# Decoder block in FP32 on one core: the next pair's transposes and gate groups ahead of the output projection, the softmax division behind the attention matmul

## The chip, the cores and the metric

The kernel runs on one core of one Trainium2 chip. The metric is the device time of one execution in microseconds (us); three executions of the kernel before took 867.24, 868.22 and 869.09 us. The measurement can tell a change of about 0.2% (1.7 us) from none.

Names used throughout: the tensor engine (PE in the profile), the vector engine (DVE), the scalar engine (ACT), GpSimd (POOL) and the queue that issues the DMAs (SP). Each works through its own list of instructions in order, and they meet only at semaphores.

## The reference

Sixteen sequences of 256 rows by 512 columns in float32 pass through three residual blocks. What matters of it:

```python
def attn(x, Wr, Wf, Wc, Wo, ln_scale):            # a gated linear recurrence along the rows
    r, f, c = silu(x @ Wr), sigmoid(x @ Wf), silu(x @ Wc)
    h = scan over rows of (f, c): h[t] = f[t] * h[t-1] + (1 - f[t]) * c[t]
    return r * rmsnorm(h, ln_scale) @ Wo
def xattn(input1, input2, ...):                   # attention from ctx to the rows
    theta = theta_w input2;  phi = phi_w input1;  g = g_w input1
    p = softmax(theta^T phi, axis=-1)
    t_x = p g;  h = relu(layernorm over both axes(t_x) * ln_gamma + ln_beta)
    return out_w h + input2
def ffn(x, weight, ...):                          # rows normalised, times a ternary matrix
    return (layernorm(x) * gamma + beta) @ ternary(weight).T + bias
x = x + attn(layernorm(x), ...)
x = x + xattn(layernorm(x), ctx, ...)
x = x + ffn(layernorm(x), ...)
```

## The kernel before

Every float32 product is made of three matmuls on values split into a high part and a low part (high x high, high x low, low x high). The scalar engine writes the high part, the vector engine the low part (`*_hi`, `*_lo`).

Two sequences make a pair, and there are eight pairs. Pair i goes through a front part (the recurrence) and a back part (cross attention and feed-forward), and the two are woven: one **step** of the loop does the front of pair i and the back of pair i-1. A step is `back(i, 0)`, `back(i, 1)` and then `mix_out(i)` on the tensor engine with `finish` on the others. `back(i, b)` handles sequence n = 2i + b - 2, so a step has two **halves**. Steps 1 to 7 follow a prologue for pair 0; two halves without front work follow at the end.

The front of a pair. `transpose_x` (L914) turns the normalised rows with the identity into four PSUM banks `XT` (the three gate banks Z0, Z1, Z2 and W4); `xt_high` and `xt_low` split them. Then come 12 **gate groups**, in the order of `GROUPS` (L62): F0, C0, F1, C1, F2, C2, F3, C3, R0, R1, R2, R3. A group is 4 chunks of 3 matmuls into bank Z[turn % 3], so a group may begin only when the group three turns earlier has been read out of its bank: F by a tanh on the scalar engine (`tf_done`), C and R by a multiplication on the vector engine after the tanh (`c_done`, `r_done`). A tree of products over rows (`up*`, `top*`, `down*`, `even*`) makes the scan out of F and C on the vector engine and GpSimd; R times the scan goes to `mix_out` (L970), which multiplies by Wo, first for rows q = 0, 1, then for q = 2, 3.

The back of a sequence. `projections` (L1007) makes g, phi and theta, `scores` four tiles of scores, `softmax` row maxima (vector engine, L1414) and exponentials with row sums (scalar engine, L774). `row_norm` (L1418) inverts the sums and `row_scale` (L1422) divides the four probability tiles, on the vector engine. `turn_prob` (L1057) transposes them, `attend` multiplies with g, `t_mean`, `t_second`, `t_var`, `t_norm` normalise over the whole tile, `attn_out` projects, `residual_2` (L1485) adds. `stats_c` (L1498) centres the rows and multiplies by the feed-forward gamma on the vector engine, `turn_z` transposes, `z_high` and `z_low` split, `feed` (L1108, L1113) multiplies with the ternary matrix.

The order of everything is written out by hand. `FILLS` is a table of how many gate chunks the tensor engine does at eleven places of a half: entry 0 ahead of the projections, 9 between phi and theta, 1 ahead of the scores, 2 ahead of `turn_prob`, 3 ahead of `attend`, then ahead of `mean_over`, `second_over`, `attn_out`, the second g projection, `feed` and the end. The first half of a step does 32 chunks (F0 to C3), the second 16 (R0 to R3). The last two halves have `keep_warm` matmuls in their place, whose results nobody reads.

At a step's start the vector engine takes the statistics of the pair after (`stats_x`, `shift_x`, L1219 to L1236) and only then does `gate_c(i, 0)` (L1248).

## Time and profile before

| | |
|---|---|
| three timed runs, median | 868.22 us (867.24 to 869.09) |
| the profiled execution: its time, its span | 865.07 us, 863.0 us |
| tensor engine busy | 752.2 us, 87% of the span |
| vector engine busy | 691.3 us, 80% |
| scalar engine busy | 424.5 us, 49% |
| GpSimd busy | 402.9 us, 47% |
| mean granted clock of the tensor engine | 0.975 of 2.4 GHz |
| one step (785.69 - 82.60, over seven steps) | 100.44 us |

The profile shows one execution. Start and length of each instruction are given in us from the start of the span, and behind an instruction that had to wait, in brackets, how long its engine stood idle and what released it. Two engines are close to full, so what ends a step changes from place to place, and shares of the span say little. The rows have to be read by place.

### The profile page before, as it was taken

To read this page: it belongs to the slowest core of one execution; us is meant where nothing else is said; L and a number is where in the kernel's file an instruction comes from. 1 tells how busy PE (TensorE), PEld (TensorE's weight loads), DVE (VectorE), ACT (ScalarE), POOL (GpSimd) and SP (SyncE) were. 2 spreads that over 40 slices of the span, in tenths; PEclk is the share of its full clock that TensorE was granted. 3 is DMA by queue.
4 is the path that set the end of the run, shared out by engine and by line. 5 is a ranking of instruction groups with operands and counts; after the bars stand their busy time and mean duration, and the time that the engine had idled before them with its cause. 6 is when DMAs were issued, how large, how long until landed. Compare 5 with 4: busy or idle time off the path is not lost.

```text
span 863.0 us, 11505 instructions
## 1 busy us (share of the span) xinstructions
PE 752.2 (87%) x3392; PEld 578.8 (67%) x3392; DVE 691.3 (80%) x1391; ACT 424.5 (49%) x843; POOL 402.9 (47%) x494
## 2 busy tenths in 40 slices
PE   2976999799987999879997999879998799979986
PEld 2854777477764876557774777648766587747774
DVE  4886779887899779887798878996798957987774
ACT  4552665256634566336652566345563375424451
POOL 0266236652647317562366526473175623565131
PEclk9998999999999999989999999999999999998999
DMA  7602201130101302012011301013020100111010
GB/s 221 194 17 58 50 25 49 50 73 0 50 23 49 73 0 73 24 49 49 24 49 48 73 0 50 23 49 73 0 73 24 49 1 26 49 49 25 0 50 24
DMA packets 15478, 40.65 MB, mean 47 GB/s; under 512 B 3680, under 2 KB 4192, under 8 KB 15456
## 3 DMA queue, kind: packets, MB, share of 16 engines
q1 hardware_dynamic: 13808, 40.38, 17.6%
q10 hardware_dynamic: 1648, 0.01, 0.1%
q8 instruction: 10, 0.16, 0.1%
q14 instruction: 12, 0.10, 0.0%
HBM read 31.99 MB, written 8.39 MB: 47 GB/s over the span
## 4 chain that ended last, share of the span: by engine, by line
DVE 31%; PE 29%; issue 16%; POOL 16%; DMA 6%; ACT 1%; DVEq 1%; SPq 1%; POOLq 0%; ACTq 0%
DMA x_in<-in_x_dram 6%; PE z L944 4%; PE z L948 4%; PE z L945 4%; POOL fin L584 3%; DVE prob L1422 2%; PE work L1057 2%; DVE r L1311 2%; DVE pt_lo L1316 2%; DVE cs L1270 2%; POOL tt L517 2%; DVE cs L382 2%; DVE a_raw L1219 2%; PE work L967 1%; DVE cz_lo L1510 1%
## 5 line engine op out<-in xcount | busy, mean ns | idle before, releaser
L477 POOL TENSOR_TENSOR per_row<-per_row,minus_half 128x2 f32<-128x2 f32 (+1 forms) x48 | 38.6, 804 | 136.7 <-DVE per_row L1355 61.7
L960 PE MATMUL work<-wo_hi,pt_hi 128*128 128x512 f32 x128 | 60.4, 472 | 29.5 <-ACT pt_hi L715 29.2
L488 POOL TENSOR_TENSOR gs<-gs,cs 128x256 f32<-128x256 f32 x32 | 30.4, 954 | 89.6 <-DVE cs L1248 89.6
L774 ACT ACTIVATE prob<-work,per_row 128x512 f32<-128x512 f32 x64 | 43.1, 687 | 32.0 <-DVE per_row L1414 32.0
L961 PE MATMUL work<-wo_lo,pt_hi 128*128 128x512 f32 x128 | 57.4, 449 | 0.0
L960 PEld LDWEIGHTS work<-wo_hi,pt_hi 128*128 128x128 f32 x128 | 27.9, 218 | 42.8 <-ACT pt_hi L715 31.3
L967 PE MATMUL work<-wo_hi,pt_lo 128*128 128x512 f32 x128 | 48.6, 444 | 9.0 <-DVE pt_lo L1316 6.7
L944 PE MATMUL z<-xt_hi,wr_hi 128*128 128x512 f32 x128 | 53.0, 414 | 1.7 <-DVE r L1248 0.7
L1443 DVE TENSOR_TENSOR pt_lo<-work,pt_hi 128x512 fp32r<-128x512 f32 x64 | 41.6, 685 | 15.8 <-ACT pt_hi L780 15.8
L944 PE MATMUL z<-xt_hi,wf_hi 128*128 128x512 f32 x128 | 51.7, 404 | 0.1
L944 PE MATMUL z<-xt_hi,wc_hi 128*128 128x512 f32 x128 | 51.3, 401 | 0.0
L784 ACT ACTIVATE th_hi<-gt 128x512 fp32r<-128x512 f32 x16 | 10.1, 631 | 83.1 <-DVE gt L1473 83.1
L945 PE MATMUL z<-xt_hi,wr_lo 128*128 128x512 f32 x128 | 50.3, 393 | 0.0
L948 PE MATMUL z<-xt_lo,wr_hi 128*128 128x512 f32 x128 | 50.3, 393 | 0.0
L948 PE MATMUL z<-xt_lo,wf_hi 128*128 128x512 f32 x128 | 50.3, 393 | 0.0
L945 PE MATMUL z<-xt_hi,wc_lo 128*128 128x512 f32 x128 | 50.3, 393 | 0.0
L948 PE MATMUL z<-xt_lo,wc_hi 128*128 128x512 f32 x128 | 50.2, 393 | 0.0
L945 PE MATMUL z<-xt_hi,wf_lo 128*128 128x512 f32 x128 | 50.2, 392 | 0.0
L496 POOL TENSOR_TENSOR tt<-fs,cs 128x256 f32<-128x256 f32 x32 | 31.2, 974 | 34.0 <-DVE cs L1248 23.1
L712 ACT ACTIVATE fs<-cs 128x512 f32<-128x512 f32 x32 | 19.9, 622 | 54.9 <-DVE cs L1306 54.9
L584 POOL TENSOR_TENSOR fin<-res,bias_bc 128x512 f32<-128x512 f32 x32 | 45.0, 1428 | 0.0
L780 ACT ACTIVATE pt_hi<-work 128x512 fp32r<-128x512 f32 x64 | 33.1, 604 | 22.9 <-PE work L1057 22.9
(194 smaller groups left out, 2378.3 us busy)
## 6 DMA issues: line engine op xcount, KB each, us to landing
x_in<-in_x_dram SPq DMA_DIRECT2D x16, 512.0 KB, 6.6
res<-in_x_dram SPq DMA_DIRECT2D x32, 256.0 KB, 3.8
cx<-in_ctx_dram SPq DMA_DIRECT2D x32, 256.0 KB, 3.8
out_dram<-fin SPq DMA_DIRECT2D x32, 256.0 KB, 3.2
prob<-in_L_attn_Wf_dram SPq DMA_DIRECT2D x1, 1024.0 KB, 9.6
res<-in_L_attn_Wr_dram SPq DMA_DIRECT2D x1, 1024.0 KB, 13.5
prob<-in_L_ffn_weight_dram SPq DMA_DIRECT2D x1, 1024.0 KB, 6.1
res<-in_L_attn_Wo_dram SPq DMA_DIRECT2D x1, 1024.0 KB, 6.6
```

Source lines behind the costliest of these rows:

```text
L477: pool.tensor_tensor(out_ap, in_ap, minus_half[:, 0:width], ALU.pow).then_inc(done, 1)
L496: pool.tensor_tensor(product, fb, ca, ALU.mult).then_inc(up0_t, 1)
L584: pool.tensor_tensor(fin[:, s, :], res[:, b * ST + s, :], bias_bc[:, :], ALU.add)\
L774: act.activation(prob[:, k, :], SC[k][:, :], ACT.Exp, bias=nmax[:, k:k + 1], accum_out=rsum[:, k:k + 1]).then_inc(exp_done, 1)
L780: act.activation(pt_hi[:, k, :], W[k][:, :], ACT.Copy).then_inc(pt_hi_done, 1)
L944: pe.matmul(bank[:, :], w_hi[m][:, k, cut], xt_hi[:, k, :], start=(k == 0), stop=False)
L945: pe.matmul(bank[:, :], w_lo[m][:, k, cut], xt_hi[:, k, :], start=False, stop=False)
L948: mm = pe.matmul(bank[:, :], w_hi[m][:, k, cut], xt_lo[:, k, :], start=False, stop=(k == KT - 1))
L960: pe.matmul(Y[q][:, :], rh_hi[:, k, cut], wo_hi[:, k, :], start=(k == 0), stop=False)
L961: pe.matmul(Y[q][:, :], rh_hi[:, k, cut], wo_lo[:, k, :], start=False, stop=False)
L967: mm = pe.matmul(Y[q][:, :], rh_lo[:, k - 1, q * P:(q + 1) * P], wo_hi[:, k - 1, :], start=False, stop=(k == KT))
L1443: dve.tensor_tensor(pt_lo[:, k, :], W[k][:, :], f32(pt_hi[:, k, :]), ALU.subtract)\
```

## The change

It has four parts.

The tensor engine: `transpose_x` of pair i+1 and its first three gate groups (F0, C0, F1, 12 chunks, `EARLY`) move from behind `mix_out` and the start of the next step into the second half of this one: the transposes to two places ahead of `second_over` and `attn_out`, the chunks (4, 3 and 5, table `NEXT`) ahead of `turn_z`, ahead of `feed` and behind it. The first half then starts with the fourth group, C1, and has 20 chunks. `mix_out` does q = 2 and 3 together. The R groups come in earlier entries of `FILLS`.

The softmax division: the probabilities stay undivided. The vector engine inverts the four sums in one instruction; the tensor engine turns them into a row for all partitions (`turn_rinv`, 4 transposes inside `attend`), the scalar engine copies it (`rinv_bc`), and the vector engine multiplies the attention result in `t_mean`.

The gates: `gate_r` and some of `gate_f`, `gate_c` take earlier places on the scalar and vector engines; `gate_r(i, 3)` leaves `mix`.

The feed-forward rows: centring goes to the scalar engine (`centre_c`, ahead of `square_c`), and gamma is multiplied in when the transposed rows are split, in `z_high` and `z_low`, four instructions of 256 columns each in place of two of 512.

```diff
+    EARLY = 3 * KT
...
-                for dst, src in ((theta_bc, theta_b), (phi_bc, phi_b), (g_bc, g_b),
-                                 (scale_bc, ln_scale), (beta_c, ffn_beta)):
+                for dst, src in ((theta_bc, theta_b), (phi_bc, phi_b), (g_bc, g_b), (scale_bc, ln_scale),
+                                 (beta_c, ffn_beta), (gamma_c, ffn_gamma)):
...
+                act.wait_ge(rinv_t, n + 1)
+                need(act, t_x_done, n)
+                act.activation(rinv_bc[:, :], W[0][:, :], ACT.Copy).then_inc(rinv_bc_done, 1)
...
+            def centre_c(n, b):
+                for s in range(ST):
                     act.wait_ge(c_mean_done, n * ST + (s + 1))
+                    act.activation(fz[:, s, :], res[:, b * ST + s, :], ACT.Identity, bias=c_mean[:, s:s + 1])\
+                       .then_inc(zg_done, 1)
...
-            def transpose_x(t):
+            def transpose_x(t, tiles):
                 pe.wait_ge(xn_done, t * QT + QT)
-                need(pe, r_done, t * KT)
-                for k in range(KT):
-                    if k == KT - 1:
-                        need(pe, m_ve_done, t)
+                for k in tiles:
+                    if k < KT - 1:
+                        need(pe, r_done, t * KT + (k + 2 - KT) if not isinstance(t, int) or t > 0 else 0)
+                    else:
+                        need(pe, t_x_done, t * 2 - 2)
...
-                mix_part(t, range(ST, QT - 1))
-                if next_x:
-                    transpose_x(t + 1)
-                mix_part(t, range(QT - 1, QT))
+                mix_part(t, range(ST, QT))
...
-                pe.wait_ge(prob_done, n * KT + KT)
+                pe.wait_ge(exp_done, n * KT + KT)
...
+            def turn_rinv(n):
+                pe.wait_ge(rinv_done, n + 1)
+                for k in range(KT):
+                    mm = pe.transpose(W[0][:, k * P:(k + 1) * P], rinv[:, k:k + 1].to_broadcast([P, P]), ident[:, :])
+                mm.then_inc(rinv_t, 1)
...
-            pe.wait_ge(r_done, KT)
-            keep_warm(10)
-            mix_out(0, True)
-            FILLS = ((6, 4, 6, 0, 4, 2, 4, 2, 2, 2, 0), (1, 0, 5, 1, 2, 1, 2, 2, 0, 1, 1))
+            pe.wait_ge(bias_done, 1)
+            transpose_x(1, range(KT))
+            gates(1, 0, EARLY)
+            mix_out(0)
+            FILLS = ((6, 2, 4, 0, 2, 1, 2, 1, 1, 1, 0), (2, 1, 6, 3, 2, 0, 0, 0, 0, 2, 0))
+            NEXT = (0, 0, 0, 0, 0, 0, 0, 4, 3, 0, 5)
...
                 fill(fills[5])
+                turn_next(range(0, 2))
                 second_over(n)
                 fill(fills[6])
+                turn_next(range(2, KT))
                 attn_out(n)
                 fill(fills[7])
+                fill_next(7)
...
-            def row_scale(n, k):
-                dve.wait_ge(rinv_done, n * KT + (k + 1))
-                dve.tensor_scalar(prob[:, k, :], prob[:, k, :], rinv[:, k:k + 1], None, ALU.mult)\
-                   .then_inc(prob_done, 1)
...
+            def row_norm(n):
+                dve.wait_ge(exp_done, n * KT + KT)
+                dve.reciprocal(rinv[:, :], rsum[:, :]).then_inc(rinv_done, 1)
...
-                dve.bn_stats(t_raw[:, :], W[4][:, :]).then_inc(t_raw_done, 1)
+                dve.wait_ge(rinv_bc_done, n + 1)
+                dve.tensor_tensor(gt[:, :], W[4][:, :], rinv_bc[:, :], ALU.mult).then_inc(t_x_done, 1)
+                dve.wait_ge(t_x_done, n + 1)
+                dve.bn_stats(t_raw[:, :], gt[:, :]).then_inc(t_raw_done, 1)
...
-                    dve.scalar_tensor_tensor(out=fz[:, s, :], in0=res[:, b * ST + s, :], scalar=c_mean[:, s:s + 1],
-                                             in1=gamma_bc[:, :], op0=ALU.subtract, op1=ALU.mult)\
-                       .then_inc(zg_done, 1)
...
                 t_mean(n)
+                if second:
+                    gate_r(i, 2)
                 t_second(n)
+                if second:
+                    gate_r(i, 3)
                 t_var(n)
```

Where it moves the instructions. The tensor engine, from the last matmuls of `mix_out` over the loop's branch to the step's first gate chunks; `z` is a gate bank, `wf` and `wc` the F and C weights, `pt` the buffer that holds R times the scan here. Before:

```order
L967 MATMUL work<-wo_hi,pt_lo 128x512 [waits rh_lo_done] x2
L1207 UNCONDITIONAL_BRANCH
L1207 ISA
L944 MATMUL z<-xt_hi,wf_hi 128x512 [waits xt_hi_done,xt_lo_done]
L945 MATMUL z<-xt_hi,wf_lo 128x512
L948 MATMUL z<-xt_lo,wf_hi 128x512 [waits xt_lo_done]
```

Now (the twelve matmuls of C1, then the first of F2):

```order
L985 MATMUL work<-wo_hi,pt_lo 128x512
L1245 UNCONDITIONAL_BRANCH
L1245 ISA
L962 MATMUL z<-xt_hi,wc_hi 128x512 [waits tf_done]
L963 MATMUL z<-xt_hi,wc_lo 128x512
L966 MATMUL z<-xt_lo,wc_hi 128x512
...
L962 MATMUL z<-xt_hi,wf_hi 128x512 [waits c_done]
L963 MATMUL z<-xt_hi,wf_lo 128x512
L966 MATMUL z<-xt_lo,wf_hi 128x512
```

The step's first chunks waited for the split rows; now C1 waits for the tanh of F0 (`tf_done`) and F2 for the vector engine's `gate_c(i, 0)` (`c_done`).

The vector engine at the same place, from the end of `finish` to `gate_c(i, 0)`. `xt_lo` is the low part of the transposed rows, `a_raw` and `a_mv` the statistics. Before:

```order
L1242 TENSOR_TENSOR xt_lo<-work,xt_hi 128x512 [waits xt_hi_done]
L1345 SCALAR_TENSOR_TENSOR res,per_row<-work,per_row,res 128x512 [waits wo_mm,res_here_1,m_rstd_done]
L1345 SCALAR_TENSOR_TENSOR res,per_row<-work,per_row,res 128x512 [waits wo_mm]
L1350 TENSOR_SCALAR per_row<-per_row 128x2 [waits x1_done]
L1367 TENSOR_TENSOR pt_lo<-tt,pt_hi 128x512 [waits fx_hi_done] x2
L1355 TENSOR_SCALAR per_row<-per_row 128x2 [waits b_sq_done]
L1690 UNCONDITIONAL_BRANCH
L1690 ISA
L1219 BN_STATS a_raw<-x_in 128x6 [waits x_here]
```

Now:

```order
L1391 TENSOR_SCALAR per_row<-per_row 128x2 [waits b_sq_done]
L1713 UNCONDITIONAL_BRANCH
L1713 ISA
L1257 BN_STATS a_raw<-x_in 128x6 [waits x_here]
L1257 BN_STATS a_raw<-x_in 128x6 x3
L1260 BN_AGGR a_mv<-a_raw 128x2 x4
L1261 ISA
L1265 TENSOR_SCALAR per_row<-a_mv 128x4 [waits a_mv_done]
L1273 REGISTER_ALU
L1274 SCALAR_TENSOR_TENSOR per_row<-a_mv,per_row 128x4 [waits a_rstd_done]
L1285 ISA
L1286 SCALAR_TENSOR_TENSOR cs<-cs,z 128x512 [waits tc_done]
```

The low parts of the rows are gone from here; the statistics still stand ahead of the gate (the last row), which is what F2 on the tensor engine waits for.

The vector engine in the second half, from the attention result to `t_var`; `t_s` holds the tile's statistics, `r` an R gate. Before:

```order
L1448 BN_STATS t_raw<-work 128x6 [waits av_mm]
L1450 MEMSET t_s 128x1 [waits t_raw_done]
L1451 BN_AGGR t_mv<-t_raw 128x2
L1453 TENSOR_SCALAR t_s<-t_mv,cols 128x1 [waits t_mv_done]
L1458 TENSOR_SCALAR t_s<-t_s,work 128x1 [waits mean_mm]
L1459 TENSOR_SCALAR t_s<-cols,work 128x1
L1461 SCALAR_TENSOR_TENSOR t_s<-t_s,t_mv 128x1 [waits t_dist_done]
L1463 SCALAR_TENSOR_TENSOR gt<-work,t_s,gamma_lt 128x512
L1468 TENSOR_SCALAR t_s<-work 128x1 [waits sec_mm]
```

Now:

```order
L1458 TENSOR_TENSOR gt<-work,rinv_bc 128x512 [waits rinv_bc_done,av_mm]
L1460 BN_STATS t_raw<-gt 128x6 [waits t_x_done]
L1462 MEMSET t_s 128x1 [waits t_raw_done]
L1463 BN_AGGR t_mv<-t_raw 128x2
L1465 TENSOR_SCALAR t_s<-t_mv,cols 128x1 [waits t_mv_done]
L1286 SCALAR_TENSOR_TENSOR r<-r,z 128x512 [waits tr_done]
L1470 TENSOR_SCALAR t_s<-t_s,work 128x1 [waits mean_mm]
L1471 TENSOR_SCALAR t_s<-cols,work 128x1
L1473 SCALAR_TENSOR_TENSOR t_s<-t_s,t_mv 128x1 [waits t_dist_done]
L1475 SCALAR_TENSOR_TENSOR gt<-gt,t_s,gamma_lt 128x512
L1286 SCALAR_TENSOR_TENSOR r<-r,z 128x512 [waits tr_done]
L1480 TENSOR_SCALAR t_s<-work 128x1 [waits sec_mm]
```

The multiplication by the inverted sums stands ahead of the statistics, and two R gates stand between their instructions.

## Rows read from the trace of the kernel before

**Rows 1.** The page: busy time, share of span and instruction count of each engine.

```profile
PE 752.2 (87%) x3392; PEld 578.8 (67%) x3392; DVE 691.3 (80%) x1391; ACT 424.5 (49%) x843; POOL 402.9 (47%) x494
```

**Rows 2.** Timeline, vector engine, four step boundaries: start, us, engine, line, operation, [idle before].

```profile
82.60 0.16 DVE L1381 TENSOR_SCALAR per_row<-work 128x4 f32<-128x4 f32 x1 [4.61 <-PE work L981]
...
484.86 0.16 DVE L1381 TENSOR_SCALAR per_row<-work 128x4 f32<-128x4 f32 x1 [0.28 <-PE work L981]
...
584.73 0.16 DVE L1381 TENSOR_SCALAR per_row<-work 128x4 f32<-128x4 f32 x1 [0.29 <-PE work L981]
...
785.69 0.16 DVE L1381 TENSOR_SCALAR per_row<-work 128x4 f32<-128x4 f32 x1 [0.29 <-PE work L981]
```

**Rows 3.** Timeline, tensor engine, step 5: first score and first low feed-forward matmuls.

```profile
505.40 0.47 PE L1033 MATMUL work<-ph_hi,th_hi 128*128 128x512 f32 x1 [0.25 <-DVE ph_lo L1398]
...
533.38 1.79 PE L1113 MATMUL work<-wq,cz_lo 128*128 128x512 f32 x7
...
541.38 0.50 PE L1033 MATMUL work<-ph_hi,th_hi 128*128 128x512 f32 x1 [0.34 <-ACT th_hi L762]
...
568.45 0.50 PE L1113 MATMUL work<-wq,cz_lo 128*128 128x512 f32 x1 [0.40 <-DVE cz_lo L1510]
```

**Rows 4.** Timeline, tensor engine, step 5's start: second part of the output projection, first gate chunk.

```profile
484.69 0.48 PE L960 MATMUL work<-wo_hi,pt_hi 128*128 128x512 f32 x1
...
492.13 0.40 PE L944 MATMUL z<-xt_hi,wf_hi 128*128 128x512 f32 x1
```

**Rows 5.** Timeline, scalar engine, step 5's start: squares, copies of the normalised rows, tanh.

```profile
489.19 0.73 ACT L725 ACTIVATE gt<-res,per_row 128x512 f32<-128x512 f32 x1
...
493.59 1.14 ACT L743 ACTIVATE pt_hi<-tt 128x512 fp32r<-128x512 f32 x2
494.63 0.71 ACT L725 ACTIVATE gt<-res,per_row 128x512 f32<-128x512 f32 x1
...
496.19 0.58 ACT L685 ACTIVATE fs<-z 128x512 f32<-128x512 f32 x1
496.80 0.42 ACT L697 ACTIVATE gs<-fs 128x256 f32<-128x256 f32 x1
```

**Rows 6.** Timeline, vector engine and GpSimd, step 5's start: means, statistics, shift, gate.

```profile
487.79 0.86 DVE L1350 TENSOR_SCALAR per_row<-per_row 128x2 f32<-128x2 f32 x1
488.85 1.29 DVE L1242 TENSOR_TENSOR xt_lo<-z,xt_hi 128x512 fp32r<-128x512 f32 x2 [0.20 <-ACT xt_hi L680]
...
497.24 2.47 DVE L1219 BATCH_NORM_STATS2 a_raw<-x_in 128x6 f32<-128x512 f32 x4 [0.76 <-DMA x_in<-in_x_dram]
...
501.58 2.34 DVE L1236 SCALAR_TENSOR_TENSOR per_row<-a_mv,per_row 128x4 f32<-128x4 f32 x1 [1.21 <-POOL per_row L477]
503.85 0.68 DVE L1248 SCALAR_TENSOR_TENSOR cs<-cs,z 128x512 f32<-128x512 f32 x1
...
501.52 2.38 POOL L568 TENSOR_TENSOR cx<-cx,res 128x1024 f32<-128x1024 f32 x1
```

**Rows 7.** Step 5's output projection: timeline, then a window (PE, PEld, DVE, ACT, POOL busy, clock).

```profile
574.38 0.50 PE L960 MATMUL work<-wo_hi,pt_hi 128*128 128x512 f32 x1 [3.11 <-ACT pt_hi L715]
...
574.72:577.67 2.95, 2.95 (x9) 2.06 (x7) 2.95 (x7) 2.80 (x6) 2.95 (x2) 0.51 0.00 0
```

**Rows 8.** Timeline, second halves: vector engine's scaling in step 5, last half's transposes.

```profile
545.94 1.93 DVE L1422 TENSOR_SCALAR prob<-prob,per_row 128x512 f32<-128x512 f32 x2
...
838.25 1.97 PE L1057 MATMUL work<-ident,prob 128*128 128x128 f32 x16 [1.25 <-DVE prob L1422]
```

**Rows 9.** Timeline, the half after the last step: scores to feed-forward, without gate work.

```profile
801.70 0.39 PE L1033 MATMUL work<-ph_hi,th_hi 128*128 128x512 f32 x1
...
823.28 1.09 ACT L798 ACTIVATE cz_hi<-work 128x512 fp32r<-128x512 f32 x2 [0.26 <-PE work L1097]
...
825.89 2.03 PE L1113 MATMUL work<-wq,cz_lo 128*128 128x512 f32 x8
```

**Rows 10.** Timeline, vector engine, prologue, ahead of the first output projection.

```profile
66.72 0.42 DVE L380 TENSOR_TENSOR tt<-fs,cs 128x248 f32<-128x248 f32 x1 [3.96 <-POOL cs L382]
```

189 lines of the change are left out of this document (96 added, 93 removed).

## The prediction, made before the run

> **What bounds the kernel now.** I read the page first [rows 1]: two engines are nearly full, the tensor engine at 87% and the vector engine at 80%, so neither alone sets the time. Then the step: from one `m_ve` (L1381) to the next, seven steps take 785.69 - 82.60 = 703.09 us, 100.44 each [rows 2]; the steps are the kernel, and what the change does to one counts seven times. So I cut step 5 into five stages by its own rows. Stage 1 runs from L1381 (484.86) to the first score matmul of the first half (505.40): 20.54 us. Stage 2 to that half's first low feed-forward matmul (533.38): 27.98. Stage 3 to the second half's first score (541.38): 8.00. Stage 4 to its low feed-forward (568.45): 27.07. Stage 5 to the next L1381 (584.73): 16.28. Together 99.87 [rows 2, 3]; the mean step is 0.57 longer.
>
> In stages 4 and 5 the vector engine's chain ends last: the tensor engine stands idle, 3.11 us ahead of the output projection alone [rows 7]. In stage 1 the tensor engine works without a gap from the output projection through gate chunks and projections, and the score waits 0.25 us for the vector engine [rows 3]. The change puts gate work into stage 5's gap; so what is asked of it is what the tensor engine does afterwards.
>
> **Stage 1, the costly one.** The three gate banks are full when the output projection ends, with F0, C0 and F1. C1 must wait for the scalar engine's tanh of F0, F2 for the vector engine's gate of C0. I walk both queues, with L1381 at zero. A 512-column matmul takes 0.24 us (eight take 2.03, seven 1.79 [rows 3, 9]), a chunk 0.7.
>
> Scalar engine: its copy of the normalised rows began at 493.59, 8.73 after zero. The squares ahead of it began at 489.19 although the mean was ready at 487.79 + 0.86 = 488.65; copies of transposed rows stood between, and they are gone. So the copy begins at 8.2, the second squares 1.04 later (494.63 - 493.59), the tanh of F0 1.56 after that (496.19 - 494.63), and it ends 0.58 later, at 11.4 [rows 5, 6]. The scalar engine's order puts that tanh behind the squares. The tensor engine's 24 matmuls of rows 2 and 3 begin at 484.69 and, without transposes between, end at -0.2 + 5.6 = 5.4 [rows 4]. It stands idle for 6.0 us, then does C1 (2.8), to 14.2.
>
> Vector engine: variance at 10.9 behind the second squares, then the statistics. From their start to the end of C0's gate it took 503.85 + 0.68 - 497.24 = 7.29 us, of which 2.34 are a 128x4 `shift_x` that ended with GpSimd's 2.38 us addition (L568) that began beside it [rows 6]. Nothing moves that pair. It gains 0.76 (its wait for the DMA, which now starts behind the last store) and four low parts, two of which took 1.29 [rows 6]. Still C0 is free only at 11.1 + 7.3 = 18.4. Until then F2 and all behind it on the tensor engine wait: 4.2 us more. Queued there are two chunks (1.4), 12 projection matmuls (2.8), a chunk (0.7), six theta matmuls (1.4), four transposes (0.5), two chunks (1.4): 8.2. The first score comes at 26.7 instead of 20.54. Bounds: 22.4, if C0's gate is done when C1 ends; 28.3, if the slow clock (below) falls on these 8.2 us.
>
> **Stages 2 to 5.** Stage 2 loses nine chunks behind the scores (20 to 11, 6.3 us). But they were cover, not the chain: the half behind the last step, with no gate work, still takes 825.89 - 801.70 = 24.19 from score to low feed-forward [rows 9]. To that I add 0.45 for four more transposes inside `attend` (by L1057's 16 in 1.97 [rows 8]); 0.65 for the multiplication by the inverted sums (no row has it; the nearest is one PSUM low part, 1.29 / 2 [rows 6]; bounds 0.5 and 1.0); 0.9 for the scalar engine, which now centres and squares before it splits, in four pieces of 256 columns at 0.42 against 1.09 for both halves [rows 5, 9]; and 0.6 for gates on the vector engine between. 26.8, bounds 25.5 and 28: a gain of 1.2. The division that leaves the vector engine is worth what the transposes waited for it, 1.25 us where nothing covers it [rows 8], and nothing where chunks do.
>
> Stage 3 has two chunks more (1.4) and loses waits of about 0.9: 8.5. Stage 4: scores 2.8, six chunks 4.2, so the transposes come at 7.0 and the exponentials no longer matter; transposes 1.7, three chunks 2.1, `attend` 2.8 + 0.45 to 14.0. Then the vector engine: 0.9 for the multiplication with its wait, 1.25 statistics, gate R2 0.65, 0.6 second moment, 0.65 gamma, gate R3 0.6, 1.0 to `t_norm` at 19.6; 1.5 to `attn_out`, 1.5 to the residual, 1.55 to the mean; the scalar engine's centring 1.1, squares 1.75 and splits 1.7 to 28.7; the last high matmuls 0.95. 29.9 with the waits between, against 27.07. Bounds 28 and 31: the gates fit into waits, or the new low parts (`xt_low`, 0.65 each) get in the way. Stage 5 loses a gate (0.6) of the chain: 15.8. The copy of the inverted sums (one more scalar-engine instruction in a half, behind four it must do first) and the one wide load fewer on SP's queue lie beside other work and cost nothing; the scalar engine is busy 49% [rows 1]. The five chunks behind `feed` end before the first part of `mix_out` can start, so they cost nothing; but that chain is the vector engine's and does not shorten with the gap filled.
>
> **The sum.** 26.7 + 26.8 + 8.5 + 29.9 + 15.8 = 107.7, 7.26 over the mean step. Six steps: +43.6. Step 7 has no next pair, so no statistics ahead of C0's gate (stage 1 22.4) and no low parts (stage 4 29.2): 102.7, +2.3. Prologue: bias, transposes and low parts of pair 1 now stand ahead of the vector engine's wait of 3.96 [rows 10], which hides most: +1.6, bounds 0 and 4. The two last halves: 2 x 2.0 for the terms of stage 2, less 1.0 of the 1.25: +3.0. Together +50.5 on the profiled execution's 865.07: 915.6. That execution lies 3.15 under the median of 868.22, well inside the range; I say 916.
>
> **The clock.** In step 5 the tensor engine idled 3.11 us and then ran 2.95 us at a granted 0.51, its lower level [rows 7]. In the sum such a stretch falls on C1, which has time. The rival is that the second wait, 4.2 us, brings another, on the 8.2 us that end stage 1: half the rate for about 3 us, 1.6 us a step, 927. The Trainium skill ("TensorE: Matmul & The Clock Gate", Part 1: The HAM clock gate) says that the throttled level is the default and that activity releases it; by that rule this rival is the likelier of the two, and the sum would be 927. The trace agrees for an idle time of 3.11 us and doesn't show two in a row.
>
> **Rivals.** (a) The clock: 927, chance 0.15. (b) The hole is smaller: C0's gate is early, because the addition on GpSimd does not hold the shift, or the scalar engine is sooner. Stage 1 is 22.4, the step 103.4, six steps +17.8, the rest +6.9: 890. The shift's 2.34 speaks against it: chance 0.16. (c) Faster: the vector engine decides. It is relieved, in each half, of four scalings (two took 1.93 [rows 8]), and in stage 1 of 2.4 of low parts and 0.76 of waiting. If F2 finds its bank free when it comes, so that stage 1 is the vector engine's old chain less these (17.4), and stages 2, 4 and 5 shorten by 1.2, 1.2 and 0.6, a step is 94 and the kernel 825. It decides from the point where C0's gate ends before 14.2, C1's end; by the rows it ends at 18.4. Chance 0.13. (d) The parts cancel: stage 1 at 22.4, stage 4 unchanged at 27.1, prologue and end at nothing: 868. Chance 0.03.
>
> **How the numbers follow.** The sum's own case (893 with stages 2 and 4 at their low ends, 932 at their high ends) has 0.53. 916 is its time. Left out of the range are the faster case and most of the equal one below (0.15) and what lies past 932 above: 872 to 932. Slower by over 0.2%, which is about what a measurement here can tell from none: 0.53 + 0.15 + 0.16 = 0.84. Within 0.2%: 0.03. Faster: 0.13.
>
> **What would show it.** In the profile after, steps of about 107 us between the `m_ve` rows; on the tensor engine, behind the last output matmul, an idle time of 6 us released by the scalar engine's tanh, then one of 4 us ahead of the first F2 matmul released by C0's gate on the vector engine; no 3.11 us gap ahead of the output projection, and yet the same distance from the low feed-forward to L1381; first score some 26 us behind it. If the second idle time is missing, (b) or (c) holds. If the tensor engine runs at 0.5 in the projections, it is (a). I am wrong altogether if the statistics of the next rows do not stand ahead of the gate in time, or if stage 2 shrinks with its chunks to well under 25 us.

## The result, and the profile after

The changed kernel takes 931.07 us (median of 4 runs, 928.96 to 933.95) against 867.73 before: 1.0735 times as long, 95% interval 1.0704 to 1.0766. The forecast was 916 with a range of 872 to 932, so the direction is as forecast and the time lies 15 us above the forecast and at the range's upper end; one of the four lies past it. The profiled execution took 930.88 us, its span is 929.1.

The page of the changed kernel first: the line of busy times, then four groups of its table (line, engine, operation, count | busy us, mean ns | idle time ahead and what ended it).

```profile
PE 779.4 (84%) x3482; PEld 610.6 (66%) x3482; DVE 635.7 (68%) x1295; ACT 462.0 (50%) x923; POOL 402.9 (43%) x494
...
L962 PE MATMUL z<-xt_hi,wc_hi 128*128 128x512 f32 x128 | 58.6, 458 | 40.2 <-ACT fs L689 40.2
L962 PE MATMUL z<-xt_hi,wf_hi 128*128 128x512 f32 x128 | 56.0, 437 | 15.1 <-DVE cs L1286 14.9
...
L985 PE MATMUL work<-wo_hi,pt_lo 128*128 128x512 f32 x128 | 41.3, 426 | 15.3 <-POOL pt_lo L629 15.3
L629 POOL TENSOR_TENSOR pt_lo<-r,pt_hi 128x512 fp32r<-128x512 f32 x8 | 38.9, 4868 | 34.4 <-ACT pt_hi L717 34.4
```

Against [rows 1] the vector engine fell from 691.3 to 635.7 us of work, and the kernel became longer: the load went down, the waits went up. The table names three. The tensor engine waits 40.2 us for the scalar engine's tanh (seven times 5.75), 14.9 us for the vector engine's gate (six times 2.5), and 15.3 us in the output projection for a low part on GpSimd (that of the first output row block is GpSimd's in both kernels, L625 before, L629 now).

The steps come next, by the rows at which `m_ve` is made (L1412, L1381 before) and the first score and low feed-forward matmuls of the fourth step (timeline: start, us, engine, line, operation, [idle before <- released by]).

```profile
86.78 0.16 DVE L1412 TENSOR_SCALAR per_row<-work 128x4 f32<-128x4 f32 x1 [5.14 <-PE work L997]
...
415.23 0.16 DVE L1412 TENSOR_SCALAR per_row<-work 128x4 f32<-128x4 f32 x1 [4.56 <-PE work L997]
...
524.58 0.16 DVE L1412 TENSOR_SCALAR per_row<-work 128x4 f32<-128x4 f32 x1 [4.55 <-PE work L997]
...
849.20 0.16 DVE L1412 TENSOR_SCALAR per_row<-work 128x4 f32<-128x4 f32 x1 [4.55 <-PE work L997]
```

```profile
443.60 0.40 PE L1046 MATMUL work<-ph_hi,th_hi 128*128 128x512 f32 x1
...
470.26 2.04 PE L1135 MATMUL work<-wq,cz_lo 128*128 128x512 f32 x8
...
478.87 0.39 PE L1046 MATMUL work<-ph_hi,th_hi 128*128 128x512 f32 x1
...
508.70 2.03 PE L1135 MATMUL work<-wq,cz_lo 128*128 128x512 f32 x8
```

Seven steps take 849.20 - 86.78 = 762.42 us, 108.9 each, against 100.44 [rows 2]. Cut as the prediction cut step 5 [rows 2, 3], the fourth step reads:

| us | stage 1 | stage 2 | stage 3 | stage 4 | stage 5 | step |
|---|---|---|---|---|---|---|
| before, step 5 | 20.54 | 27.98 | 8.00 | 27.07 | 16.28 | 99.87 |
| forecast | 26.7 | 26.8 | 8.5 | 29.9 | 15.8 | 107.7 |
| after, step 4 | 28.37 | 26.66 | 8.61 | 29.83 | 15.88 | 109.35 |

Four of the five stages came out within 0.15 us of the forecast; stage 1 is 1.7 longer. Its rows, first on the engines that the tensor engine waits for, then on the tensor engine itself:

```profile
426.04 0.58 ACT L689 ACTIVATE fs<-z 128x512 f32<-128x512 f32 x1
...
431.02 2.30 DVE L1274 SCALAR_TENSOR_TENSOR per_row<-a_mv,per_row 128x4 f32<-128x4 f32 x1 [1.21 <-POOL per_row L481]
433.24 0.68 DVE L1286 SCALAR_TENSOR_TENSOR cs<-cs,z 128x512 f32<-128x512 f32 x1
...
430.96 2.34 POOL L572 TENSOR_TENSOR cx<-cx,res 128x1024 f32<-128x1024 f32 x1
```

```profile
426.67 0.79 PE L962 MATMUL z<-xt_hi,wc_hi 128*128 128x512 f32 x1 [5.75 <-ACT fs L689]
...
433.97 0.79 PE L962 MATMUL z<-xt_hi,wf_hi 128*128 128x512 f32 x1 [2.63 <-DVE cs L1286]
```

With L1412 (415.23) at zero: the tanh of F0 ends at 11.39 (forecast 11.4), and the first wait is 5.75 us (6.0). The shift takes 2.30 us beside GpSimd's addition of 2.34, and C0's gate ends at 433.92, at 18.69 (18.4). The second wait is 2.63 us and not 4.2, because C1 took 4.7 us where 2.8 was assumed. From the first F2 matmul to the first score 9.63 us pass, where 8.2 was assumed. The windows (busy us and instruction count of PE, PEld, DVE, ACT, POOL, then granted clock, DMA share and GB/s) say why:

```profile
420.90:426.70 5.80, 0.05 (x2) 0.03 (x1) 3.23 (x11) 4.61 (x10) 0.80 (x2) 0.72 0.00 0
426.70:430.00 3.30, 3.30 (x8) 2.62 (x9) 3.00 (x9) 3.02 (x6) 0.61 (x2) 0.50 0.00 0
430.00:432.50 2.50, 1.34 (x6) 0.72 (x4) 1.48 (x1) 0.00 (x0) 2.50 (x2) 0.95 0.00 0
432.50:435.00 2.50, 1.03 (x3) 0.84 (x4) 1.49 (x3) 0.00 (x0) 1.53 (x2) 0.73 0.00 0
435.00:437.50 2.50, 2.50 (x8) 1.99 (x7) 0.00 (x0) 0.00 (x0) 0.00 (x0) 0.59 0.00 0
437.50:440.00 2.50, 2.50 (x12) 2.00 (x12) 0.00 (x0) 0.37 (x1) 0.00 (x0) 1.00 0.00 0
```

Behind 5.8 us of idle time the granted clock is 0.50, the lower of the two levels (1.2 GHz), for about 3.5 us; it returns to full, the second wait comes, and some 3 us behind that are at the lower level again. The first stretch costs nothing, since C1 ends at 16.1 and C0's gate comes at 18.7; the second lies on the path.

Stage 5 has the length of the forecast, with another wait inside:

```profile
513.29 4.87 POOL L629 TENSOR_TENSOR pt_lo<-r,pt_hi 128x512 fp32r<-128x512 f32 x1 [3.48 <-ACT pt_hi L717]
518.12 4.56 POOL L553 TENSOR_TENSOR fs<-fs 128x512 f32<-128x512 f32 x3
...
518.21 0.73 PE L985 MATMUL work<-wo_hi,pt_lo 128*128 128x512 f32 x2 [2.13 <-POOL pt_lo L629]
...
518.21:522.40 4.19, 4.19 (x11) 3.31 (x12) 1.82 (x3) 0.00 (x0) 3.90 (x3) 0.59 0.31 62
```

The gap of 3.11 us ahead of the output projection [rows 7] is gone. Its place is taken by 2.13 us inside the projection, in which the tensor engine waits for the low part on GpSimd (L629, 4.87 us), and by 4.2 us at a granted clock of 0.59 behind it. The sums of squares (L553) start on GpSimd only when the low part is done and end at 522.68. `m_ve` waits for the matmuls of their mean (L997), which come at 523.60, without a wait of their own, behind the projection's first half.

### The profile page after: what moved, and what is told of

Its sections match the earlier page's. It is cut to its first block, busy times and chain, and to the rows that moved or that the text cites. A ratio compares the mean times of both kernels' runs of the same rounds, so it can differ in the third digit from the quotient of the medians.

```text
span 929.1 us, 11712 instructions
## 1 busy us (share of the span) xinstructions
PE 779.4 (84%) x3482; PEld 610.6 (66%) x3482; DVE 635.7 (68%) x1295; ACT 462.0 (50%) x923; POOL 402.9 (43%) x494
## 3 DMA queue, kind: packets, MB, share of 16 engines
q1 hardware_dynamic: 13664, 40.12, 15.3%
## 4 chain that ended last, share of the span: by engine, by line
PE 30%; issue 21%; POOL 21%; DVE 15%; ACT 9%; DVEq 1%; DMA 1%; POOLq 0%; ACTq 0%; SPq 0%
POOL pt_lo L629 4%; PE z L962 4%; PE z L963 4%; PE z L966 4%; POOL fs L553 4%; POOL per_row L481 3%; POOL fin L588 2%; PE work L1130 2%; PE work L1070 2%; PE work L1006 2%; PE work L1007 2%; PE work L1135 2%; PE work L1012 2%; ACT prob L776 2%; DVE a_raw L1257 1%
## 5 line engine op out<-in xcount | busy, mean ns | idle before, releaser
L962 PE MATMUL z<-xt_hi,wc_hi 128*128 128x512 f32 x128 | 58.6, 458 | 40.2 <-ACT fs L689 40.2
L962 PE MATMUL z<-xt_hi,wf_hi 128*128 128x512 f32 x128 | 56.0, 437 | 15.1 <-DVE cs L1286 14.9
L481 POOL TENSOR_TENSOR t_s<-t_s,minus_half 128x1 f32<-128x1 f32 x16 | 12.0, 748 | 129.8 <-DVE t_s L1480 129.8
L492 POOL TENSOR_TENSOR gs<-gs,cs 128x256 f32<-128x256 f32 x32 | 25.6, 804 | 89.2 <-DVE cs L1286 89.2
L727 ACT ACTIVATE gt<-res,per_row 128x512 f32<-128x512 f32 x32 | 23.0, 719 | 81.4 <-DVE per_row L1386 80.9
L962 PEld LDWEIGHTS z<-xt_hi,wc_hi 128*128 128x128 f32 x128 | 27.2, 213 | 48.7 <-ACT fs L689 43.2
L978 PE MATMUL work<-wo_hi,pt_hi 128*128 128x512 f32 x128 | 55.4, 433 | 0.0
L963 PE MATMUL z<-xt_hi,wc_lo 128*128 128x512 f32 x128 | 55.2, 431 | 0.0
L985 PE MATMUL work<-wo_hi,pt_lo 128*128 128x512 f32 x128 | 41.3, 426 | 15.3 <-POOL pt_lo L629 15.3
L629 POOL TENSOR_TENSOR pt_lo<-r,pt_hi 128x512 fp32r<-128x512 f32 x8 | 38.9, 4868 | 34.4 <-ACT pt_hi L717 34.4
L1423 DVE SCALAR_TENSOR_TENSOR ph_lo<-work,cols,ph_hi 128x512 fp32r<-128x512 f32 x16 | 11.9, 747 | 48.0 <-ACT ph_hi L761 48.0
```

The lines of the kernel that those rows point to most:

```text
L481: pool.tensor_tensor(out_ap, in_ap, minus_half[:, 0:width], ALU.pow).then_inc(done, 1)
L629: pool.tensor_tensor(rh_lo[:, 0, :], r2[:, 0, :], f32(rh_hi[:, 0, :]), ALU.subtract)\
L962: pe.matmul(bank[:, :], w_hi[m][:, k, cut], xt_hi[:, k, :], start=(k == 0), stop=False)
L963: pe.matmul(bank[:, :], w_lo[m][:, k, cut], xt_hi[:, k, :], start=False, stop=False)
L978: pe.matmul(Y[q][:, :], rh_hi[:, k, cut], wo_hi[:, k, :], start=(k == 0), stop=False)
L985: mm = pe.matmul(Y[q][:, :], rh_lo[:, k - 1, q * P:(q + 1) * P], wo_hi[:, k - 1, :], start=False, stop=(k == KT))
```

## The experiments

Theory after the comparison: stage 1 is a row of two waits, of which the later, C0's gate, sets the end, and it carries the lower clock with it; stage 5 has become GpSimd's. The times of all runs, each with before on the same chip; stages are of a middle step of the profiled execution. Stages 4 and 5 trade some 1.5 us with each other from step to step (a stretch at the lower clock falls into one or the other), so their sum is shown.

| run | us | to before, 95% interval | stage 1 | stages 4 + 5 | step |
|---|---|---|---|---|---|
| before | 867.73 | | 20.5 | 43.4 | 99.9 |
| after | 931.07 | 1.0735 (1.0704 to 1.0766) | 28.4 | 45.7 | 109.4 |
| addition later | 910.69 | 1.0489 (1.0432 to 1.0547) | 24.9 | 45.7 | 105.8 |
| idle time filled | 920.78 | 1.0634 (1.0588 to 1.0680) | 27.0 | 45.7 | 108.0 |
| tanh early | 927.60 | 1.0717 (1.0669 to 1.0766) | 28.4 | 45.7 | 109.3 |
| tanh and gate early | 864.55 | 0.9974 (0.9951 to 0.9996) | 19.0 | 45.6 | 99.7 |
| low part on vector engine | 924.67 | 1.0657 (1.0619 to 1.0696) | 28.5 | 44.9 | 108.7 |
| all edits | 855.66 | 0.9843 (0.9801 to 0.9885) | 18.9 | 44.9 | 99.1 |
| all, additions too | 841.26 | 0.9693 (0.9668 to 0.9718) | 17.4 | 43.0 | 95.5 |
| all, additions, two chunks later | 833.92 | 0.9628 (0.9586 to 0.9670) | 17.4 | 42.1 | 94.6 |
| two chunks later alone | 924.72 | 1.0656 (1.0622 to 1.0690) | 27.0 to 29.7 | 44.1 to 44.9 | 107.0 to 109.7 |
| before, division alone | 872.45 | 1.0045 (1.0025 to 1.0066) | 21.0 | 43.3 | 101.0 |
| before, low part | 858.69 | 0.9891 (0.9860 to 0.9922) | 20.8 | 42.9 | 99.8 |
| before, low part and additions | 854.92 | 0.9865 (0.9834 to 0.9895) | 20.9 | 42.2 | 99.2 |

### What holds C0's gate: GpSimd's addition later

```diff
                     norm_x(i + 1)
-                ctx_plus(n, b)
                 if gates and b == 0:
                     even_g(i, 0)
+                ctx_plus(n, b)
+                if gates and b == 0:
                     even_g(i, 1)
```

> The changed kernel with one edit: in the first half, GpSimd's addition L572 (2.34 us) stands behind its first gate product instead of ahead of it, so that it runs after C0's gate. Theory (the shift_x of the next pair is held by that addition, 2.30 us, and C0's gate with it): the shift takes about 0.17 us, C0's gate is free 16.7 us behind L1412 instead of 18.7, about when C1 ends (16.1), so the second wait of the tensor engine falls from 2.6 us to about 0.5 and no second stretch at the lower clock follows. First score at about 24.9 instead of 28.4, six steps 3.5 shorter, 910 us. Rival (the shift is slow for a reason of its own, or the addition only blocks the next instruction in the row): no change, 931 us.

Measured: 910.69 us, stage 1 24.9 in every middle step. The tensor engine's first wait, the vector engine's rows of the shift and C0's gate, and GpSimd's addition behind them:

```profile
417.65 0.79 PE L963 MATMUL z<-xt_hi,wc_hi 128*128 128x512 f32 x1 [5.75 <-ACT fs L690]
...
422.00 0.16 DVE L1275 SCALAR_TENSOR_TENSOR per_row<-a_mv,per_row 128x4 f32<-128x4 f32 x1 [1.21 <-POOL per_row L481]
422.12 0.69 DVE L1287 SCALAR_TENSOR_TENSOR cs<-cs,z 128x512 f32<-128x512 f32 x1
...
423.64 2.40 POOL L572 TENSOR_TENSOR cx<-cx,res 128x1024 f32<-128x1024 f32 x1
```

The same 128x4 instruction takes 0.16 us without the addition beside it and 2.30 with it. So 2.1 us of holding were worth 3.5 us a step: the gate came 2.1 sooner, the wait behind C1 all but vanished (the gate is free at 16.6, C1 ends at 16.1), no stretch at the lower clock followed, and 1.4 more came back. The first wait, 5.75 us for the tanh, is as long as it was.

### The clock: idle time filled

```diff
+            def warm_w4(count):
+                for _ in range(count):
+                    pe.matmul(W[4][:, :], w_hi[R][:, 0, 0:P], xt_hi[:, 0, :], start=True, stop=True)
...
                 mix_part(t, range(ST, QT))
+                if warm:
+                    pe.wait_ge(m_ve_done, t + 1)
+                    warm_w4(23)
...
+                if b == 0 and with_gates and load_next:
+                    fill(KT)
+                    warm_w4(18)
+                    fill(fills[0] - KT)
+                else:
+                    fill(fills[0])
```

> The changed kernel with matmuls added whose results nobody reads: 23 of 512 columns behind each output projection (5.4 us, into the idle 5.75 us ahead of C1) and 18 ahead of the first F2 chunk (4.2 us, into the wait for C0's gate). Nothing else moves, and both waits end at the same events. Theory (the extra 1.7 us of stage 1 over the sum's 26.7 is the tensor engine's granted clock at its lower level behind the idle time): the granted clock is 1.00 through stage 1, the 8.2 us of work behind C0's gate take 8.2 instead of 9.6, first score at about 27.0 instead of 28.4, six steps 1.4 shorter, 922 us. Rival (the clock is not what makes it longer): 931 us, or more if the added matmuls are in the way.

Measured: 920.78 us, first score at 27.04. The windows of the filled first wait, of C1, of the filled second wait and of the work behind it:

```profile
415.90:421.60 5.70, 5.47 (x24) 4.08 (x22) 3.28 (x10) 4.47 (x9) 0.70 (x1) 1.00 0.00 0
421.60:424.60 3.00, 2.85 (x12) 2.35 (x13) 2.77 (x8) 2.87 (x7) 0.70 (x1) 1.00 0.00 0
424.60:429.20 4.60, 4.50 (x20) 3.29 (x19) 3.28 (x6) 0.30 (x1) 3.38 (x2) 1.00 0.00 0
429.20:431.80 2.60, 2.60 (x12) 2.10 (x13) 0.00 (x0) 0.00 (x0) 0.74 (x1) 1.00 0.00 0
```

The clock is 1.00 throughout these windows, and more work on the tensor engine makes the kernel 10 us shorter. Stage 1 is 1.4 us shorter in the mean of the six steps: 1.4 of the 1.7 us by which the forecast's stage 1 was too short. It is no remedy: C0's gate still comes at the same time.

### Two waits in a row: the tanh early, then the gate too

```diff
                 rh_high(t)
                 ctx_high(t * 2)
+                if load_next:
+                    gate_f(t + 1, 0)
+                    gate_c(t + 1, 0)
...
-                    gate_f(i, 0)
-                    gate_c(i, 0)
                     gate_f(i, 1)
```

> The changed kernel with the scalar engine's tanh of F0 and C0 moved ahead of the squares of the rows, into its idle time right behind the matmuls of the mean square (L997). The vector engine's order is as it was. Theory (two waits stand in a row, and the second alone sets the end: C0's gate behind the statistics and the shift, free at 18.7): the first wait of 5.75 us is gone, C1 ends at 8.5, the second wait grows to about 10 us, first score at 26.9 to 28.4 instead of 28.4; 922 to 931 us. Rival (the wait for the tanh of F0 is what the stage loses): first score 5.75 us earlier, 7 times, 891 us.

Measured: 927.60 us, stage 1 28.4 as before the edit, with the tensor engine's longest wait gone. C0's gate and the first F2 matmul behind it:

```profile
430.55 0.67 DVE L1287 SCALAR_TENSOR_TENSOR cs<-cs,z 128x512 f32<-128x512 f32 x1
...
431.27 0.80 PE L963 MATMUL z<-xt_hi,wf_hi 128*128 128x512 f32 x1 [10.24 <-DVE cs L1287]
```

The whole of the first wait went into the second, which is 10.24 us now. Only step 7, which has no statistics ahead of the gate, gained (102.85 for 106.11). The longest wait of the page was worth nothing by itself in the other six. With the vector engine's side as well:

```diff
                 residual_1(t, 0)
+                if load_next:
+                    gate_c(t + 1, 0)
                 variance_b(t * 2, 0)
...
                         shift_x(i + 1)
-                    gate_c(i, 0)
```

> The run before with one edit more: the vector engine's gate of C0 stands behind the first half's residual (in an idle time of 1.73 us) and so ahead of the next rows' statistics and shift. Theory: both waits of the tensor engine are gone; its own queue (5.7 of output projection, 2.8 of C1, 8.2 of F2 and projections) would put the first score at 16.7. But the vector engine's low part of phi still stands behind the shift, which ends at 18.1 beside GpSimd's addition, so the score comes at about 19.1 instead of 28.4: six steps 9.3 shorter, step 7 7.3 shorter, 868 us. Rival 1 (the shift does not hold phi): 16.7, 854 us. Rival 2 (the early move itself costs, by contention or by the clock, beyond the two waits): above 890 us.

Measured: 864.55 us, stage 1 19.0, rival 1 and rival 2 out. The early tanh alone was worth 3.5 us, which the intervals of the two runs do not tell from none; with the early gate it is 66.5. So the earlier wait is worth something only when the later one goes too. The reverse does not hold: with the addition later, the later wait went alone and 20 us with it. The early gate without the early tanh was not run. What is left is the wait that was foreseen, for phi's low part behind the held shift:

```profile
403.80 2.31 DVE L1275 SCALAR_TENSOR_TENSOR per_row<-a_mv,per_row 128x4 f32<-128x4 f32 x1 [1.21 <-POOL per_row L481]
...
406.99 0.47 PE L1047 MATMUL work<-ph_hi,th_hi 128*128 128x512 f32 x1 [2.38 <-DVE ph_lo L1426]
```

With both waits gone the change's loss is gone, and there is hardly a gain either (0.9974).

### Stage 5: the low part, the additions

```diff
-                pool.wait_ge(rh_hi_done, t * KT + 1)
-                pool.tensor_tensor(rh_lo[:, 0, :], ...).then_inc(rh_lo0_done, 1)
                 sum_sq(t)
...
                 rh_product(t, 1)
+                dve.wait_ge(rh_hi_done, t * KT + 1)
+                dve.tensor_tensor(rh_lo[:, 0, :], ...).then_inc(rh_lo0_done, 1)
```

> The changed kernel with the low part of the first output row block (L629) on the vector engine, behind its second product of the mix, instead of on GpSimd; everything else as it is. Theory (stage 5 is no longer set by the vector engine's chain but by GpSimd, whose low part takes 4.87 us and holds first the output projection for 2.13 us and then the sums of squares): the output projection runs through in 5.6 us from 29.4 - 24.0 = 5.4 behind the low feed-forward, the sums of squares end about 3 us sooner, stage 5 is about 11.9 us instead of 15.87, seven steps 4.0 shorter, 903 us. Rival (the vector engine's chain decides stage 5, as the sum of the prediction has it; one instruction more on it): 16.5 us, 935 us.

Measured: 924.67 us. The theory was right about the wait and wrong about the gain; GpSimd's three additions, the first of them by itself, and the tensor engine's matmuls of the mean square show it, and two rows of GpSimd in the kernel before are put beside them:

```profile
507.89 8.09 POOL L553 TENSOR_TENSOR fs<-fs 128x512 f32<-128x512 f32 x3 [4.72 <-ACT fs L711]
507.89 4.97 POOL L553 TENSOR_TENSOR fs<-fs 128x512 f32<-128x512 f32 x1 [4.72 <-ACT fs L711]
...
516.03 1.05 PE L994 MATMUL work<-avg,fs 128*128 128x1 f32 x8 [1.33 <-POOL fs L553]
```

```profile
71.97 4.87 POOL L625 TENSOR_TENSOR pt_lo<-r,pt_hi 128x512 fp32r<-128x512 f32 x1 [5.28 <-ACT pt_hi L715]
...
574.41 3.08 POOL L625 TENSOR_TENSOR pt_lo<-r,pt_hi 128x512 fp32r<-128x512 f32 x1 [3.48 <-ACT pt_hi L715]
```

The output projection now runs through, but the three additions, started 5 us sooner, take 8.09 us, where they took 4.56 in the changed kernel. The first alone takes 4.97 beside the vector engine's products, as long as the low part (4.87) did at that place; the other two take 1.56 and 1.26. The holding moved on to the next instruction of GpSimd; about 1 us a step was gained instead of 4. The low part itself took 3.08 us in the steps of before and 4.87 in its prologue, where no gate stands among the vector engine's products and low parts, as none does in the changed kernel's mix.

The next run has these edits and the early tanh and gate together, with GpSimd's addition L572 in the first half one place further back than above:

```diff
                     even_g(i, 0)
                     even_g(i, 1)
+                    ctx_plus(n, b)
```

> The changed kernel with the edits of the last two runs together (tanh of F0 and C0 right behind the mean square, C0's gate ahead of the statistics; the low part L629 on the vector engine) and GpSimd's addition L572 behind its second gate product, so that it holds neither the shift nor phi's low part. Theory: stage 1 is set by the tensor engine's queue, 17.0 us (19.0 with the addition where it was), stage 5 is 11.9; steps of about 94, against 100.4 before the change: 822 us. Rival 1 (stage 5 doesn't shrink): 850 us. Rival 2 (what the early chunks save in the gap is given back in the later stages): 855 us or more.

Measured: 855.66 us, 1.6% faster than before, but 34 us over the expectation; stage 5 was 15.0 for 11.9, which is rival 1 (the time, 855, is the one that rival 2 names), and stage 1 18.9 for 17.0. The tensor engine's wait for the additions (8.08 us for three here too, 4.98 of them the first), and the windows of the wait and of what follows:

```profile
477.16 1.73 PE L997 MATMUL work<-avg,fs 128*128 128x1 f32 x8 [1.82 <-POOL fs L553]
...
475.30:477.16 1.86, 0.04 (x2) 0.00 (x1) 0.57 (x1) 0.00 (x0) 1.66 (x2) 1.00 0.08 18
477.16:483.60 6.44, 6.44 (x20) 5.38 (x21) 3.03 (x7) 2.96 (x7) 3.51 (x3) 0.51 0.82 216
```

Behind 1.86 us of idle time the second half of the output projection ran 6.4 us at 0.51. With the additions on the vector engine:

```diff
                 rh_low(t, 3)
+                for e in range(1, KT):
+                    dve.wait_ge(sq_done, t * KT + (e + 1))
+                    need(dve, hsq_done, t * (KT - 1) + (e - 1))
+                    dve.tensor_tensor(fs[:, 0, :], fs[:, 0, :], fs[:, e, :], ALU.add).then_inc(hsq_done, 1)
```

> The run with all edits, and the three additions of the squares (L553), which took 8.08 us on GpSimd there, on the vector engine behind its last low part of the mix. Theory (what is left of stage 5 is GpSimd's additions, which the vector engine's work beside them stretches; the wait of 1.82 us for them also brings the lower clock upon the output projection's second half, 2 us of stage 1): no GpSimd work in the mix, the mean square is ready when the output projection's first half ends, stage 5 about 13.3 instead of 15.0, stage 1 about 17.0 instead of 18.9, steps of 95.4, 830 us. Rival (three instructions more on the vector engine, 0.6 each, delay the chain by as much as they save): 855 us.

Measured: 841.26 us; steps of 95.46 in four of seven, as expected (stage 1 17.4, stage 5 13.1), while the other three, each with a stretch at the lower clock that the four do not have, were 0.7 to 1.7 longer. The last half took 2.9 more, with 10.2 us at the lower clock behind a wait of 1.98 us for the vector engine; the changed kernel has a wait of 1.99 at the same place and runs on at the full clock. The additions, the wait for them, and that stretch of the last half:

```profile
467.29 2.28 DVE L1372 TENSOR_TENSOR fs<-fs 128x512 f32<-128x512 f32 x3
...
469.63 1.05 PE L989 MATMUL work<-avg,fs 128*128 128x1 f32 x8 [0.59 <-DVE fs L1372]
...
818.10:828.30 10.20, 9.36 (x23) 7.10 (x24) 4.45 (x13) 1.24 (x2) 0.56 (x1) 0.50 0.00 0
```

Three additions take 2.28 us here against 8.09, and the wait for them is 0.59 us. The same two pieces of work, moved in the kernel before, are the control; first the low part alone, then both:

> The kernel before with the low part of the first output row block (L625) on the vector engine instead of GpSimd, at the same place as in the changed kernel's run. Theory (the two engines hold each other: beside L625 and the sums of squares the vector engine's products and low parts take 1.78, 1.18 and 1.77 us where they take 0.68 elsewhere): 0.6 more work, some 2 us less of holding, stage 5 about 1.5 shorter, 857 us. Rival (the holding moves on to the next instruction, so that only the added work is left): 872 us.

> The control for the run with all edits and the additions: the kernel before with the same two pieces of GpSimd's work in the mix on the vector engine (the low part L625 and the three additions L549), none of the change's parts. Theory: 1.8 us more work on the vector engine in the mix, some 2.6 less of being held; stage 5 about 14.5 instead of 15.8 in the run with the low part alone, 850 us. If the change's parts are worth nothing once their waits are gone, the two runs come out alike; by their expectations they are 20 us apart.

Measured: 858.69 and 854.92 us. The low part alone gave about what was expected (857), by another way: the vector engine is still held (the first addition takes 3.16 us, as the low part took 3.08; stage 5 15.8, 0.5 shorter and not 1.5, 3.5 us over seven steps), and 2.9 us come from stage 1, whose steps of 22.2 and 22.5, with a stretch at the lower clock, are not there in this run. The additions shortened stage 5 to 15.1, 0.7 a step; the times give 3.8 us by the medians and 2.3 by the ratios, of 8.7 expected, and the two intervals overlap. Between the control (0.9865) and the changed kernel with its waits removed (0.9693) lie 13.7 us: that much the change's parts are worth with their waits removed, where 20 was expected. The control leaves one edit out, GpSimd's addition L572 one place back. In the kernel before the score waits only 0.25 us for phi's low part, which stands behind that addition [rows 3], so little can be had from it there; it was not run.

### Stage 4, and the division alone

```diff
-            FILLS = (..., (2, 1, 6, 3, 2, 0, 0, 0, 0, 2, 0))
+            FILLS = (..., (2, 1, 4, 3, 4, 0, 0, 0, 0, 2, 0))
```

> The changed kernel with two of the six chunks ahead of the second half's probability transposes moved behind attention (four ahead, four behind instead of two). Theory of the prediction's stage 4 (the transposes come when the six chunks are done, not when the exponentials are): transposes 1.4 us sooner; of that the two chunks behind attention give back about half, since the mean's matmul then waits for them: stage 4 29.1 instead of 29.84, 926 us. Rival (stage 4 is the vector engine's chain from the exponentials on): no change, 931 us.

Measured: 924.72 us. Stage 4 is 28.95 for 29.83 in the four steps that have no stretch at the lower clock there, so the chunks did set the time of the transposes. They still do: the second half's transposes start behind the last chunk without a wait, 0.7 us after the last exponential is done:

```profile
478.61 0.21 ACT L776 ACTIVATION_READ_ACCUMULATOR prob<-work,per_row 128x1 f32 x1
...
479.51 1.91 PE L1070 MATMUL work<-ident,prob 128*128 128x128 f32 x16
```

Added to the run with all edits and the additions:

> The run with all edits and the additions on the vector engine, and the two chunks moved behind attention as in the run before. Theory (stage 4 and the mix are independent stretches of one chain, so the gains add): stage 4 28.95 instead of 29.8, steps of 94.6, 835 us. Rival (the earlier end of stage 4 is lost in the wait for the additions or in a stretch at the lower clock, as in two of the six steps of the run with the two chunks alone): 841 us.

Measured: 833.92 us, 0.9628 of before, the fastest kernel of this study; four steps of 94.6 to 94.8, as expected, so the gains add. The other three, which have a stretch at the lower clock in stage 1, are 1.1 to 2.6 longer.

The softmax division alone, in the kernel before; the transposes, the copy and the wait for it are those of the changed kernel:

```diff
-                row_scale(n, 0)
-                row_scale(n, 1)
...
-                dve.bn_stats(t_raw[:, :], W[4][:, :]).then_inc(t_raw_done, 1)
+                dve.wait_ge(rinv_bc_done, n + 1)
+                dve.tensor_tensor(gt[:, :], W[4][:, :], prob[:, 3, :], ALU.mult).then_inc(t_x_done, 1)
+                dve.wait_ge(t_x_done, n + 1)
+                dve.bn_stats(t_raw[:, :], gt[:, :]).then_inc(t_raw_done, 1)
```

> The kernel before with the softmax division alone behind attention: no scaling of the exponentials, four transposes of the inverted sums, their copy (into a part of the exponentials' tile that is free by then, since a tile more doesn't fit) and the multiplication of the attention's result. No gate group is moved, and the feed-forward's centring stays on the vector engine. Theory of the prediction's terms: first half +0.45 (transposes; the multiplication falls into a wait of 1.60 us), second half -0.6 (the transposes' wait for the scalings) +0.45 + 0.65, last halves +1.1 and -0.15: about +0.95 a step, 868 + 7 = 875 us. Rival (relieving the vector engine, busy 80%, of four scalings a half shortens its chain by more than that): below 866 us.

Measured: 872.45 us, slower by 0.25 to 0.66%. Stage 2 is 28.7 for 28.0, 0.2 more than the added transposes' 0.45, and stage 4 is as long as before (27.06), where 0.5 more was expected. The rival is out: taking four scalings of a half from an engine that is 80% busy shortened no stage by a measurable amount.

## Why the prediction was right, and where it was 15 us short

**What bounds the kernel, and what the change asks.** Right. The gap of stage 5 was filled [rows 7], stage 5 kept its length (15.88 for 15.8), and the price was paid by the tensor engine in stage 1. "That chain is the vector engine's" was the step with the wrong owner: in the changed kernel GpSimd's low part holds the output projection, and the mean square's matmuls come behind that. The low part takes 4.87 us where it took 3.08 before. That the vector engine's products, closer together without the gate, keep it out is what the prologue's 4.87 speaks for; it was not tried apart. Stage 5 has the forecast's length because a smaller gap and a stretch at the lower clock make up what the filled gap gave: the length came out by luck.

**Stage 1.** The walk through the two queues held to 0.3 us at each event: tanh at 11.4, gate at 18.7. So did its two claims on causes. That the addition holds the shift [rows 6] was shown by moving it (0.16 us for 2.30, 20 us of the total); that C0's gate and not the tanh sets the end was shown by the early tanh, which left stage 1 at 28.4, and by the early gate on top of it, which took it to 19.0. The term that was mis-sized is the 8.2 us behind the gate, 9.63 in the run (the text's own 18.4 + 8.2 is 26.6, and it carried 26.7). That is rival (a), to which the text gave 0.15; its time, 927, is nearer than the sum's. The filled idle time shows it as the clock. The Trainium skill ("TensorE: Matmul & The Clock Gate", Part 1: The HAM clock gate) has the lower level as the default, which activity releases; by it the prediction named 927 as the likelier time, and for these two waits rule and runs agree. The row of [rows 7] already showed one idle time followed by the lower clock, and that should have weighed more than the lack of a row with two.

**Stages 2 to 4.** 26.66 for 26.8, 8.61 for 8.5, 29.83 for 29.9. The loss of nine chunks behind the scores cost nothing, since they were cover. The six chunks in stage 4 set the transposes' time, as said; moving two made it 0.9 shorter. The division alone cost 0.7 us in the first half and nothing in the second, less than the 1.1 that the text put on each.

**The sum.** Over the six steps 43.6 us were forecast, and they are 656.31 - 603.72 = 52.6 longer than the same six before; nearly all of the 9 us is the clock. Step 7 is 106.11 for 102.7: it has no second wait, so the half-rate C1 itself lies on its path (stage 1 24.0 for 22.4; 22.5 with the idle time filled), and stages 4 and 5 have each a stretch at the lower clock. The two last halves are right within 0.5 (79.9 us behind the last L1412, 77.3 before). The prologue is the other miss, 86.78 for 82.60, 4.2 us where 1.6 was taken and 0 to 4 allowed:

```profile
66.45 0.69 DVE L1613 TENSOR_TENSOR bias_bc<-work,bias_bc 128x512 f32<-128x512 f32 x1 [2.74 <-PE work L1173]
68.58 1.89 DVE L1280 TENSOR_TENSOR xt_lo<-z,xt_hi 128x512 fp32r<-128x512 f32 x3 [1.44 <-ACT xt_hi L684]
...
70.99 0.40 DVE L384 TENSOR_TENSOR tt<-fs,cs 128x248 f32<-128x248 f32 x1
```

The text let the wait of 3.96 us [rows 10] hide the bias and the low parts. The bias could not start until 66.45, when that wait was as good as over (66.72), since the tensor engine's bias matmuls end then; the transposes add 1.44 us, and the first product behind them (L384) starts at 70.99 for 66.72. A wait hides only what is ready while it lasts. (In the five other runs made from the changed kernel whose prologue is the same as far as `m_ve`, the first of its rows lies between 84.4 and 89.1 us, 87.2 in the mean; so the 4.2 is typical, and one execution tells it to some 2 us.) The upper end of the range, 932, was the sum with stages 2 and 4 at their high ends. These two came out as forecast, and the clock, step 7 and the prologue took their place, so that the time still lies inside is partly luck.

**The other rivals.** (b) and (c) needed C0's gate to end at or before C1's end; it ended 2.6 us behind it, with C1 slowed. (d) fell with them. With the gate moved ahead of the statistics the kernel came to 864.55, near (d)'s 868, but by other stages: 19.0 for 22.4 in stage 1, and stage 4 not back at 27.1 but at 29.8 and more. That an early gate gives the loss back was right.

## What to carry to other kernels

When work is moved into a gap, follow what frees the buffers it fills: here three gate banks filled early were emptied by two engines whose orders had not moved, and the wait grew where nothing had been late. Of two waits in a row the later sets the end: taking the earlier and longer one alone changed the time by under 0.5%, nearly all of the later one alone by 2%, both by 7%. A wait on the tensor engine is priced with the clock behind it, and a wait counts as cover only for what is ready within it.
